# Two decoder layers in one kernel: the weights loaded in pieces behind exponentials, and the first and the router's steps reordered

## The diff under test

The weights and the context come in 16 pieces (B 1, context 2, C 3, F 3, D 5, E 2). Before it issues each, SyncE waits for one more exponential of the loop, beginning at the second. The second pair of token tiles is a transfer of its own. In the first steps the block of scores of item 0 goes a step earlier, ahead of the tokens and projections of item 1; the keys and queries of the first two items are copied ahead of the next normalisation; the bias sum of item 0 is delayed; ScalarE waits for pack A only at the first copy of tokens. The gate matrix is made in steps 8 and 9 and not in step 12. The power that gives the router's reciprocal deviation, and the normalisation of the own tokens, go one step later. In each step weighted values now go ahead of the transposes of the heads.

```diff
+LOADS = {"A": 1, "B": 1, "C": 3, "D": 5, "E": 2, "F": 3}
...
-        load = sems("load", "first x context A B C D E F out")
+        load = sems("load", "first second x context A B C D E F out")
         loads = {"A": load.A, "B": load.B, "C": load.C, "D": load.D, "E": load.E, "F": load.F}
+        def loaded(eng, pack):
+            eng.wait_ge(loads[pack].sem, loads[pack].at(16 * LOADS[pack]))
...
+        GATE = 8
...
             elif k == 1:
+                dve.wait_ge(load.second.sem, load.second.at(16))
+            elif k == 2:
                 dve.wait_ge(load.x.sem, load.x.at(16))
...
         def gate_pe(pe):
-            pe.wait_ge(loads["C"].sem, loads["C"].at(16))
-            wait(pe, c.logits, 1)
+            loaded(pe, "C")
             nc.tensor.matmul(psQ[:, 3 * P:3 * P + E8], ones[:], w("C_gate"), start=True, stop=True).then_inc(c.gate_ps.sem, 1)
...
+            if i - 1 == GATE:
+                gate_dve(dve)
...
-            if i == PAIRS + 4:
-                gate_dve(dve)
...
             if k == PAIRS:
-                pe.wait_ge(loads["B"].sem, loads["B"].at(16))
-                pe.wait_ge(load.context.sem, load.context.at(16))
+                loaded(pe, "B")
+                pe.wait_ge(load.context.sem, load.context.at(32))
...
+            if k == GATE:
+                gate_pe(pe)
+            elif k == GATE + 1:
+                wait(pe, c.gate, 1)
...
         def pipe_pe(pe, i):
-            pipe_block(pe, i, 0)
+            if i == -1:
+                pipe_block(pe, 0, 0)
+            elif i != 0:
+                pipe_block(pe, i, 0)
+            if there(i - 2):
+                pipe_values(pe, i - 2, 0)
             if routed(i - 3):
                 pipe_headsT(pe, i - 3)
-            if there(i - 2):
-                pipe_values(pe, i - 2, 0)
-            if routed(i - 4):
-                pipe_route_tokens(pe, i - 4)
             if there(i + 2):
                 pipe_tokens(pe, i + 2)
+            if routed(i - 4) and i - 4 != PAIRS:
+                pipe_route_tokens(pe, i - 4)
             if routed(i - 3) and i != ITEMS + 1:
                 pipe_out(pe, i - 3)
+            if i - 4 == PAIRS:
+                pipe_route_tokens(pe, i - 4)
             if routed(i - 4) and i != ITEMS + 1:
                 pipe_router(pe, i - 4)
-            if i == PAIRS + 4:
-                gate_pe(pe)
             if i == ITEMS:
                 pe_hidden(pe, 0)
             pipe_block(pe, i, 1)
...
+            if k == 0:
+                loaded(act, "A")
...
             if routed(i - 3):
                 pipe_headsT_copy(act, i - 3)
+            if i - 4 == PAIRS:
+                own_route_apply(act)
             if routed(i - 4):
                 pipe_route_copy(act, i - 4)
             if there(i + 2):
                 if i + 2 == PAIRS:
-                    act.wait_ge(loads["B"].sem, loads["B"].at(16))
+                    loaded(act, "B")
                 pipe_xT(act, i + 2)
             if there(i + 3):
                 pipe_variance(act, i + 3)
             if there(i - 1):
                 pipe_exp(act, i - 1, 0)
+            if i < 0 and there(i + 2):
+                pipe_qk(act, i + 2)
             if there(i + 3):
                 pipe_apply(act, i + 3)
-            if there(i + 2):
+            if i >= 0 and there(i + 2):
                 pipe_qk(act, i + 2)
             if there(i):
                 pipe_v(act, i)
             if routed(i - 3) and not late(i - 3):
                 pipe_route_variance(act, i - 3)
-            if i - 3 == PAIRS:
-                own_route_apply(act)
...
         def pipe_pool(pool, i):
+            if routed(i - 4):
+                pipe_route_factors(pool, i - 4)
             if there(i + 1):
                 if i == -1:
-                    pool.wait_ge(loads["A"].sem, loads["A"].at(16))
+                    loaded(pool, "A")
                 pipe_key_mask(pool, i + 1)
             if there(i):
                 pipe_query_mask(pool, i)
             if there(i + 3):
                 pipe_factors(pool, i + 3)
-            if there(i + 2):
+            if i == -1:
+                pipe_plusbias(pool, 0)
+            if i >= -1 and there(i + 2):
                 pipe_plusbias(pool, i + 2)
-            if routed(i - 3):
-                pipe_route_factors(pool, i - 3)
...
         @block.sync
         def _(sp):
-            sp.dma_start(x[:, 0:2, :].rearrange("p t d -> p (t d)"), x_in[:, 0:2 * D]).then_inc(load.first.sem, 16)
+            def token_tiles(lo, hi, landed):
+                sp.dma_start(x[:, lo:hi, :].rearrange("p t d -> p (t d)"), x_in[:, lo * D:hi * D]).then_inc(landed.sem, 16)
+            halves = itertools.count(2)
+            def behind_exponentials():
+                sp.wait_ge(t.exp.sem, t.exp.at(next(halves)))
+            token_tiles(0, 2, load.first)
             sp.dma_start(wt["A"][:], packs_in["A"]).then_inc(loads["A"].sem, 16)
-            sp.dma_start(x[:, 2:TILES, :].rearrange("p t d -> p (t d)"), x_in[:, 2 * D:TILES * D]).then_inc(load.x.sem, 16)
-            for p in "FB":
-                sp.dma_start(wt[p][:], packs_in[p]).then_inc(loads[p].sem, 16)
-            sp.dma_start(context[:], ctx_in).then_inc(load.context.sem, 16)
-            for p in "CDE":
-                sp.dma_start(wt[p][:], packs_in[p]).then_inc(loads[p].sem, 16)
+            token_tiles(2, 4, load.second)
+            token_tiles(4, TILES, load.x)
+            for p in "BCFDE":
+                for n in range(LOADS[p]):
+                    behind_exponentials()
+                    part = slice(width[p] * n // LOADS[p], width[p] * (n + 1) // LOADS[p])
+                    sp.dma_start(wt[p][:, part], packs_in[p][:, part]).then_inc(loads[p].sem, 16)
+                if p == "B":
+                    for n in range(2):
+                        behind_exponentials()
+                        part = slice(B * S // 2 * n, B * S // 2 * (n + 1))
+                        sp.dma_start(context[:, part], ctx_in[:, part]).then_inc(load.context.sem, 16)
...
```

More of the change, by code:

```diff
@@ L1 @@
+import itertools
 from collections import namedtuple
@@ L516, in dve_bias_columns @@
         def dve_bias_columns(dve):
-            dve.wait_ge(loads["D"].sem, loads["D"].at(16))
+            loaded(dve, "D")
             eye = w("D_eye").rearrange("p (h s) -> p h s", s=SLOT)
@@ L527, in bias_maps_pe @@
             if n == 0:
-                pe.wait_ge(loads["D"].sem, loads["D"].at(16))
+                loaded(pe, "D")
                 pe.wait_ge(d.biasprod.sem, d.biasprod.at(3))
@@ L641, in pe_context @@
         def pe_context(pe):
-            pe.wait_ge(loads["E"].sem, loads["E"].at(16))
+            loaded(pe, "E")
             pe.wait_ge(c.masks.sem, c.masks.at(2))
@@ L652, in act_context @@
         def act_context(act):
-            act.wait_ge(loads["E"].sem, loads["E"].at(16))
+            loaded(act, "E")
             act.wait_ge(e.k_ps.sem, e.k_ps.at(1))
@@ L664, in dve_context @@
         def dve_context(dve):
-            dve.wait_ge(loads["E"].sem, loads["E"].at(16))
+            loaded(dve, "E")
             dve.wait_ge(init.late.sem, init.late.at(8))
@@ L985, in taps_pool @@
             pool.wait_ge(f.wstep.sem, f.wstep.at(5))
-            nc.gpsimd.tensor_tensor(taps[:], w("F_cw").rearrange("p (k f) -> p k f", k=3), bc(w("F_w1"), 1, 3), ALU.mult).then_inc(f.weights.sem, 1)
+            nc.gpsimd.tensor_tensor(taps[:], w("F_cw").rearrange("p (k f) -> p k f", k=3), bc(w("F_w1"), 1, 3), ALU.mult)
         def weights_pe(pe):
@@ L1165, in wide_pool @@
         def wide_pool(pool, a):
-            pool.wait_ge(loads["E"].sem, loads["E"].at(16))
-            pool.wait_ge(loads["D"].sem, loads["D"].at(16))
+            loaded(pool, "E")
+            loaded(pool, "D")
             norm_rstd(pool, a.n, 0, a.n.normed, 0)
@@ L1547, in dve_constants @@
         def dve_constants(dve):
-            dve.wait_ge(loads["A"].sem, loads["A"].at(16))
+            loaded(dve, "A")
             nc.vector.tensor_copy(identb[:], ident).then_inc(init.consts.sem, 1)
@@ L1591, in pipe_dve @@
             if i == ITEMS - 5:
-                dve.wait_ge(loads["F"].sem, loads["F"].at(16))
+                loaded(dve, "F")
                 weight_sums_dve(dve)
@@ L1756, in pipe_router @@
             if j == 0:
-                pe.wait_ge(loads["C"].sem, loads["C"].at(16))
-            elif j == 1:
-                wait(pe, c.gate, 1)
+                loaded(pe, "C")
             wait(pe, c.xT, j + 1)
@@ L1880, in pipe_act @@
                 pipe_route_variance(act, i - 3)
-            if i - 3 == PAIRS:
-                own_route_apply(act)
             if i == PAIRS:
-                act.wait_ge(loads["C"].sem, loads["C"].at(16))
+                loaded(act, "C")
                 nc.scalar.activation(selmat[:], w("C_sel", E8), ACT.Copy).then_inc(c.selmat.sem, 1)
@@ L1913, in pipe_plusbias @@
             if k == PAIRS:
-                pool.wait_ge(loads["B"].sem, loads["B"].at(16))
```

(30 more changed lines are left out.)

## The program it belongs to

```python
x = x + L0_attn(layernorm(x))            # 16 heads of 8, softmax over 64 keys
x = x + L0_xattn(layernorm(x), context)  # 4 key heads, each for 4 query heads
x = x + L0_ffn(layernorm(x))             # 8 experts, top 2, weighted by means over ALL tokens
x = x + L1_attn(layernorm(x))            # causal, keys and queries of 128 per head
x = x + L1_xattn(layernorm(x), context)  # a temperature per head from score statistics
x = x + L1_ffn(x)                        # quantised weights and activations, conv of 3
# x and context: (32, 64, 128) float32
```

## The kernel as it stood

| what | value |
|---|---|
| time, median of 3 runs | 247.57 us (245.9 to 250.26) |
| the profiled execution | 248.29 us |
| its span on the slowest core (core 3) | 246.5 us |
| spans of the 8 cores | 240.0 to 246.5 us |
| TensorE matmul busy | 215.5 us (87%) |
| VectorE, ScalarE, GpSimd busy | 149.4, 134.3, 117.0 us |
| HBM read | 8.95 MB |

### Its profile

How to read it: one execution, slowest core, us unless ns; L and a number is a source line. 1 busy time by engine, 2 the same in 40 slices (tenths; PEclk the granted TensorE clock), 3 DMA queues, 4 the chain that set the end, 5 groups by cost and what they waited for, 6 DMA issues and landing times.

```text
span 246.5 us, 8577 instructions; the slowest of 8 cores (240.0 to 246.5 us)
## 1 busy us (share of the span) xinstructions
PE 215.5 (87%) x3620; PEld 164.1 (67%) x3620; DVE 149.4 (61%) x422; ACT 134.3 (54%) x271; POOL 117.0 (47%) x145
## 2 busy tenths in 40 slices
PE   7668789999999999799999999759799999788882
PEld 4435568788778788577887768549677766557431
DVE  4235625777778777644678665792757436853644
ACT  2454645788687777726454625435356517671141
POOL 5478865788788788542674111621551021420100
PEclk9797967999999999956999999977999999999998
DMA  6999900000000000000000000000000000000000
GB/s 137 302 327 340 318 36 4 3 5 3 3 3 5 4 3 7 3 0 3 3 3 4 3 3 3 0 0 3 3 4 0 3 0 3 0 3 0 3 0 21
DMA packets 1622, 9.63 MB, mean 39 GB/s; under 512 B 176, under 2 KB 560, under 8 KB 1072
## 3 DMA queue, kind: packets, MB, share of 16 engines
q1 hardware_dynamic: 1584, 9.08, 11.9%
HBM read 8.95 MB, written 0.13 MB: 37 GB/s over the span
## 4 chain that ended last, share of the span: by engine, by line
PE 65%; DVE 13%; issue 8%; ACT 6%; DMA 3%; POOL 3%; POOLq 0%; SPq 0%; DVEq 0%; ACTq 0%
PE psO L1715 13%; PE psS L1651 7%; PE psT L1668 6%; PE psK L1626 4%; PE psT L1661 3%; DMA x<-x_tiles 3%; PE psK L1627 3%; PE psV L1638 2%; PE psS L1038 2%; PE psV L1736 2%; PE psK L334 2%; DVE maxes L1467 2%; PE psS L591 2%; PE psK L1610 2%; PE psS L512 2%
## 5 line engine op out<-in xcount | busy, mean ns | idle before, releaser
L1467 DVE TENSOR_REDUCE maxes<-psS 128x16 f32<-128x1024 f32 x32 | 39.1, 1221 | 28.2 <-PE psS L1651 27.9
L1902 POOL TENSOR_TENSOR kx<-kT,w_A 128x1024 f32<-128x1024 f32 x16 | 30.3, 1893 | 16.0 <-ACT kT L1822 16.0
L1651 PE MATMUL psS<-kx,qT 32*64 32x256 f32 x512 | 37.4, 407 | 0.1
L1668 PE MATMUL psT<-qx,kT 32*64 32x256 f32 x512 | 35.4, 392 | 0.0
L1908 POOL TENSOR_TENSOR qx<-qT,w_A 128x1024 f32<-128x1024 f32 x16 | 30.5, 1905 | 0.0
L1830 ACT ACTIVATE shifted<-psT 128x1024 f32<-128x1024 f32 x16 | 16.4, 1023 | 17.8 <-PE psT L1668 17.8
L1715 PEld LDWEIGHTS psO<-vbd,probs 128*64 128x64 f32 x512 | 17.9, 148 | 8.9 <-issue 8.9
L1715 PE MATMUL psO<-vbd,probs 128*64 128x18 f32 x512 | 19.6, 220 | 2.5 <-issue 2.5
L1830 ACT ACTIVATE probs<-psT 128x1024 f32<-128x1024 f32 x16 | 16.4, 1024 | 9.2 <-PE psT L1668 9.1
L1455 POOL TENSOR_TENSOR routerstd<-routevar,minus_half 128x2 f32<-128x2 f32 x7 | 5.0, 710 | 33.7 <-ACT routevar L1385 18.4
L1651 PEld LDWEIGHTS psS<-kx,qT 32*64 32x64 f32 x512 | 19.7, 139 | 1.6 <-issue 1.3
(11 more groups left out here) (323 smaller groups left out, 474.8 us busy)
## 6 DMA issues: line engine op xcount, KB each, us to landing
w_D<-weights_D SPq DMA_DIRECT2D x1, 2608.0 KB, 27.0
w_F<-weights_F SPq DMA_DIRECT2D x1, 1536.0 KB, 12.5
w_C<-weights_C SPq DMA_DIRECT2D x1, 1256.0 KB, 19.2
context<-ctx_T SPq DMA_DIRECT2D x1, 1024.0 KB, 15.5
x<-x_tiles SPq DMA_DIRECT2D x1, 896.0 KB, 7.4
w_E<-weights_E SPq DMA_DIRECT2D x1, 637.5 KB, 27.9
w_A<-weights_A SPq DMA_DIRECT2D x1, 330.0 KB, 4.6
w_B<-weights_B SPq DMA_DIRECT2D x1, 321.5 KB, 13.0
```

What stands on the lines that cost most here:

```text
L1467: nc.vector.tensor_reduce(maxes[:, k % 2, 2 * half:2 * half + 2, 0:2 * HG], psSS[:, :].rearrange("p (g r m) -> p g r m", g=2, m=S), AX.X, ...
L1651: last = nc.tensor.matmul(psS[g % 2][o:o + 64, n * 256:n * 256 + 256], qT4[rows_of(g), k % 4, batch(b)], kx2[rows_of(g), k % 2, :, batch(b ...
L1668: last = nc.tensor.matmul(psT[g % 2][64 * e:64 * e + 64, n * 256:n * 256 + 256], kT4[rows_of(g), k % 4, batch(2 * e + n)], qx2[rows_of(g), ...
L1902: nc.gpsimd.tensor_tensor(kx2[:, k % 2, :, :], bc(kT4[:, k % 4, :], 1, HG), bc(w("headmask"), 2, TOK), ALU.mult).then_inc(t.kx.sem, 1)
```

## Expected

TensorE was taken to set the loop's pace, so the end moves by what delays it: 2.5 + 5.5 + 3 = 11 us off 247.6, or 236.6; predicted 237 us, from 232.5 to 242.5.

## Measured

New time over old: 1.0247, so slower.

The changed kernel takes 251.74 us (median of 4 runs, 251.1 to 252.8), against 247.61 us for the kernel before in the same session. The ratio is 1.0247, with a 95% interval of 1.0191 to 1.0303: slower by 2.5%, and clear of noise, though whether by more than 2% is not settled. Ratios here are formed from the executions in which neither die of four cores fell behind at a lower clock, while the medians are of all executions; 251.74 to 247.61 alone would give 1.7%. The profiled execution took 251.15 us.

What follows compares the result with a forecast made beforehand.

Steps and rivals of the forecast that it cites:

- The start: First steps: split-off second tiles let the first score block need only the first pair; 3 us, perhaps 2.5 surviving.
- The loads: Loads queued at once: half-megabyte pieces behind exponentials remove TensorE's 2.53 us stop and about 3 us from half clock; 5.5 us.
- this way to no gain: In the loop: pieces catch TensorE's instructions, stop returns once or twice on some core, router's dip kept; 246 us; within 2%: 0.1.
- The router: Step with the router's first tokens: chain gets a step more, gate earlier; half clock costs some 4 us, 3 credited.

## Looking back

### Why the prediction was wrong

The forecast was 237 us, faster by 4%; the kernel takes 251.74 us, slower by 2.5% (1.0247, 1.0191 to 1.0303). Two parts of the change cause this, of about equal size, and each was shown by putting it back alone: the first block of scores, moved ahead of the next item's tokens, and the loads, moved beside the loop.

**The start: the step that failed first.** The prediction said that the first score block, freed from item 1, would bring 3 us of which 2.5 survive. It did come some 2.3 us earlier (12.54 us on core 2, where the kernel before had it at 14.87), and the first copy of transposed maxima (VectorE makes one for each item, so it marks how far a core is) came 4 us later (26.1 against 22.1 us, medians of the cores). I had followed one item and not what it displaced: TensorE works through its program in order, so the block waits 2.6 us for its masked keys, and item 1's tokens wait behind it, transposed at 15.7 us and not at 12.7. Five filler multiplications that had stood in that gap now stand behind the block, and the granted clock stayed at 0.50 until 34 us on core 2. Added up to 40 us, half clock took 22.2 us of the median core, against 14.0 before.

The Trainium skill's page "TensorE: Matmul & The Clock Gate", Part 1, says that half speed is the default and that activity lifts it; the trace agrees: with 12 filler multiplications in that gap half clock fell to 10.3 us, and the first copy came at 22.2 us. With the block put back in its place alone, the kernel took 247.9 us (1.0015), the first copy came at 21.7 us, and half clock took 10.2 us. So the early block costs 2.3% here.

Filler alone brought the first copy all the way back but the time only to 250.9 us (1.0179), a step of 0.7% that is within the noise; so the late first copy came through the clock, and what makes the rest of the block's cost stays open. The 4 us themselves are of single executions: with the start as before and only the router's steps changed, the first copy came at 24.8 us in one.

**The loads: traffic does stop TensorE, but pacing it was no remedy.** I said that TensorE's 2.53 us stop near 29 us was instructions held up behind weights queued all at once, and that half-megabyte pieces with gaps would free them, for 5.5 us. Two things in that failed.

First, the prize was mis-sized. The stop was on two cores of eight (3 and 6) and cost them 4 to 5 us; the next core, without it, was at 243.0 us against their 246.5, so that no more than 3.5 could come off the slowest. The fit with core 2's 240.2 us was luck: of the 6.3 us between it and core 3, 2.3 lie behind the loop.

Second, pacing moved the traffic to where all eight cores meet it. The stop near 29 us did go from the two cores. But beside the loop there are stops of 0.6 to 1.5 us, five of them on five cores ahead of the same seven matmuls, sometimes with half clock behind (6.8 us of it on core 2 at 85 us). From the 6th item's copy to the 12th's the changed kernel takes 44.3 us and not 40.8. With SyncE's waits for exponentials taken out alone, so that the same 16 pieces all go at the start, that stretch took 41.3 us, no chain had such a stop, near 29 us or in the loop, and the kernel took 247.5 us (0.9989). So the pacing costs 2.6%.

The pieces alone on the kernel before cost 1.4% (1.0135, 1.0051 to 1.022). The prediction named this way to no gain, but as one or two stops on some core, and gave it too little weight: I had looked at when a transfer could start and not at what it would meet.

With the same pieces queued all at once, as here and with the block put back as well, the place near 29 us had one stop of 0.89 us on 16 cores; with one transfer for each pack it had three of 2.5 to 2.8 us on 16. That suggests that smaller transfers or their order would have removed it without any pacing; it is not shown.

The Trainium skill's page "Runtime: NRT & Kernel Launch", Instruction fetch mechanics, has the sequencer refill its instructions in 16 KiB blocks over a DMA queue of its own, a cost "mostly hidden". The first half agrees with the profile: 29 instruction packets in 0.48 MB, some 17 KB each, on a queue other than that of the data. The second held in the loop while no weights moved: no chain of the kernel before had a wait of 0.5 us with nothing to name between 33 and 145 us. With a piece of pack F in the engines there was one of 1.52 us. That traffic beside the loop makes the stops was shown; that they are instructions coming late was not. In that stop 108 packets of data and none of instructions are recorded, the nearest of instructions starting 1 us before it and 1.5 us after its end; in the 2.53 us stop of the kernel before one of 0.02 MB was recorded within it.

**The router: right on some cores, wrong for the slowest.** The half clock of 9.6 us by the router's first tokens was to shrink, for 3 us. It was gone on three of eight cores (12th to 16th copy in 33.8 us against 38.7) and not on the others; the slowest had 36.8. In the runs that kept this part of the change, between one core and seven were free of it, with no pattern that the runs show. On the kernel before, the router's part alone gave 248.0 us (1.0017, against 246.6 of that kernel beside it), with four cores free of the dip. A dip that goes from half of the cores leaves the slowest with one; that the time hides a part of the gain so is likely, but not all of it: the stretch was 3.4 us shorter in the median of the profiled execution, and the median core of the timed ones gained only 0.7 us (240.9 against 241.6).

With both the block and the pacing put back, and the rest of the change kept, the kernel took 244.8 us, 0.9919 (0.9875 to 0.9963): what is left of the change is worth 0.8%. That is the router's steps, which alone gave nothing measurable, the separate second tiles, the copies and waits of the start, and the pieces in their new order without gaps; no run separates the last three of these. By the ratios the two losses undone singly are 2.3 and 2.6%, and together 3.3%. The difference of 1.6% has an uncertainty of about 1%, and the quotients of the medians give 1.1, 1.3 and 2.3%, so that it is not shown that the two overlap.

### What to carry to other kernels

Moving a block earlier on an in-order engine is priced by the idle time ahead of it and by everything that then stands behind it, and if that engine's clock follows its activity, also by the filler that it displaces. Spreading loads over a loop that keeps its engine busy is not free: the start, in which the engines wait anyway, was the cheaper place for 9 MB here. And a delay that strikes cores at random is only worth removing from all of them, as the slowest sets the time; read all cores before taking one core's stop as the prize, and see how much of the gap to the others lies in the stretch of the stop.

### What the runs showed of the hardware

One program runs with different clocks on different cores from the start: in the kernel before, the first stretch of half clock took 3.3 us on core 2 and 16.9 us on core 0, and the first copy of maxima came at 21.2 and 25.1 us. In the changed kernel core 2 had 27.3 us of half clock in one piece, core 0 17.0. Stops with nothing to name stood ahead of the same seven matmuls on cores that reached them at different times (61.17 to 65.25 us in the changed kernel, 58.26 us in the kernel before with the paced pieces), and without traffic beside them there was none. Traffic alone did not make one: with all 16 pieces queued at the start, core 0 moved 317 GB/s from 20 to 31 us and TensorE did not stop.
